# Moving one team's statistics, normalisation and weight splits between steps of a pipelined attention

**Trace summary.** One profiled execution on the slowest core, in us unless ns is written; L12 is line 12 of the kernel. 1 busy time (PEld: TensorE's weight loads), 2 busy tenths in 40 slices (PEclk: granted clock), 3 DMA queues, 4 the chain that ended last, 5 costly groups with the idle time before them and its releaser, 6 DMA issues. The chain is left out here.

```text
span 717.0 us, 16407 instructions
## 1 busy us (share of the span) xinstructions
PE 682.2 (95%) x6471; PEld 574.0 (80%) x6471; DVE 521.0 (73%) x1166; ACT 361.1 (50%) x700; POOL 333.9 (47%) x232
## 2 busy tenths in 40 slices
PE   8899999999999999999989999999897999999998
PEld 5678788876568999998867777777676887999998
DVE  5788888888866545432787898888888685948464
ACT  2122222126855646465658777787677253232323
POOL 2333333427955687863327887877685000000000
PEclk9999999999999999999999999999999999999999
DMA  9979000004972687733786797876530000000000
GB/s 304 365 247 55 27 27 27 27 26 123 229 195 78 198 222 215 218 86 79 159 168 149 163 189 153 185 171 152 127 74 2 2 2 14 1 27 1 26 14 27
DMA packets 67676, 81.57 MB, mean 114 GB/s; under 512 B 32930, under 2 KB 56066, under 8 KB 65266
## 3 DMA queue, kind: packets, MB, share of 16 engines
q1 hardware_dynamic: 64210, 72.68, 41.5%
q0 software_dynamic: 2816, 3.67, 2.9%
q10 hardware_dynamic: 576, 4.19, 1.4%
HBM read 60.45 MB, written 19.31 MB: 111 GB/s over the span
## 5 line engine op out<-in xcount | busy, mean ns | idle before, releaser
L2069 DVE TENSOR_REDUCE mx<-psum 112x2 f32<-112x750 f32 x128 | 115.1, 933 | 16.7 <-PE psum L2235 15.9
L1978 ACT ACTIVATE probs<-psum 125x448 f32<-125x448 f32 x192 | 91.9, 552 | 34.0 <-PE psum L2263 30.9
L1885 POOL TENSOR_TENSOR half_sum<-probs 125x896 f32<-125x896 f32 x30 | 62.5, 2085 | 28.6 <-ACT probs L1978 28.6
L899 PE MATMUL psum<-w_parts,c_parts 128*125 128x512 f32 x282 | 70.7, 402 | 1.8 <-DVE kv L655 1.8
L2263 PEld LDWEIGHTS psum<-qpk,kpk 128*128 128x128 bf16 x768 | 47.3, 99 | 24.6 <-ACT probs L1978 11.0
L2263 PE MATMUL psum<-qpk,kpk 128*128 128x112 bf16 x768 | 63.7, 215 | 2.8 <-ACT probs L1978 0.8
L2235 PE MATMUL psum<-kpk,qpk 96*128 96x375 bf16 x256 | 62.9, 328 | 2.9 <-DVE mx L2069 2.8
L1891 POOL TENSOR_TENSOR tile_sum<-half_sum,probs 125x896 f32<-125x896 f32 x30 | 62.7, 2090 | 6.0 <-issue 3.7
L899 PEld LDWEIGHTS psum<-w_parts,c_parts 128*125 128x125 f32 x282 | 51.4, 185 | 15.4 <-DVE kv L655 2.7
L1579 ACT ACTIVATE ctx_all<-psum,cols 128x448 f32<-128x448 f32 (+1 forms) x40 | 22.4, 561 | 80.9 <-PE psum L1745 80.9
L1551 POOL TENSOR_TENSOR rs<-ve,mhalf 112x4 f32<-112x4 f32 (+1 forms) x5 | 4.4, 886 | 108.1 <-DVE ve L1594 108.1
(11 more groups left out here) (259 smaller groups left out, 1628.3 us busy)
## 6 DMA issues: line engine op xcount, KB each, us to landing
we<-in_we SPq DMA_DIRECT2D x12, 1024.0 KB, 5.9
kparts_d<-kp SPq DMA_DIRECT2D x16, 562.5 KB, 5.2
kpk<-kparts_d SPq DMA_DIRECT2D x32, 281.2 KB, 4.3
ctx_all<-in_ctxT SPq DMA_DIRECT2D x16, 375.0 KB, 5.7
kpk<-kparts_d SPq DMA_DIRECT2D x32, 187.5 KB, 4.7
we<-in_we ACTq DMA_DIRECT2D x4, 1024.0 KB, 12.0
kpk<-kparts_d SPq DMA_DIRECT2D x32, 93.8 KB, 4.1
qparts_d<-qp SPq DMA_DIRECT2D x16, 168.0 KB, 4.1
```

What stands on the lines that cost most here:

```text
L899: ins = pe.matmul(banks[B_KV[t]][0:KT, :], parts_of[:, x, k, t * KT:(t + 1) * KT], w_parts[:, k, w], start=(k == 0 and (x, w) == SPLIT[0]) ...
L1885: pool.tensor_tensor(half_sum[:, m], probs[:, m, 0], probs[:, m, 1], ALU.add)\
L1978: act.activation(probs[:, m, t, g * HU * SQ:(g + 1) * HU * SQ], banks[B_ST[u % 3]][0:KT, 0:HU * SQ], ACT.Exp, scale=SCALE)\
L2069: dve.tensor_reduce(mx[:, n % 2, MAX_AT + 2 * j:MAX_AT + 2 * j + 2], psum[0:SQ, first:first + 2, 0:SK], AX.X, ALU.max)\
```

**Starting point.**

- median of 3 runs: 722.25 us (722.21 to 724.38)
- the profiled execution: its own time, its span: 718.8 us, 717.0 us
- PE / DVE / ACT / POOL busy over the span: 95% / 73% / 50% / 47%
- granted TensorE clock over the span: 0.995
- step 10 (end of its `add_x` less that of the step ahead): 10.92 us
- step 11: 15.01 us
- step 12: 11.12 us
- step 13: 11.55 us
- step 14: 11.27 us

**Task.**

```python
def _L1_xattn_ref(...):          # 16 heads of 16, per sequence
    scores = jnp.einsum('bhqd,bhkd->bhqk', Q, K) / scale
    weights = jax.nn.softmax(scores, axis=-1)
    attn = jnp.einsum('bhqk,bhkd->bhqd', weights, V)
    return attn @ Wo.T + bo

def _L1_ffn_ref(hidden_states, wi, bi, wo, bo, lora_A, lora_B, gate_w, gate_b):
    scores = jax.nn.softmax(logits, axis=-1)
    top_v, top_i = jax.lax.top_k(scores, TOP_K)      # 2 of 8 experts
    ...
        inter = hidden_states @ wi.T + bi + (hidden_states @ lora_A[e].T) @ lora_B[e].T
        h = jax.nn.relu(inter)
        expert_out = h @ wo.T + bo
        out = out + gate[..., None] * expert_out

x = x + _L1_xattn_ref(_layernorm(x), ctx_1024, ...)
x = x + _L1_ffn_ref(_layernorm(x), ...)
```

**Change tried.** The statistics of sequence 0 go to the end of step 8 and those of sequence 1 to the end of step 9; the variances (`team_variances`) to step 10 ahead of VectorE's third maximum; GpSimd's inverse root from step 11 to step 10. The normalisation (`team_rows`) goes from the end of step 14 to step 13, ahead of the third maximum, and TensorE's transposes of it from the head of step 15 into step 14, behind `shift_turn(15)`. ScalarE's high splits of steps 13 and 14 go from unit 2 to the end of the step, ahead of `spread_shift`; those of step 15 from unit 2 to unit 6, behind `gate_exp`. ScalarE copies the transposes at unit 0 of step 15, before at unit 1. VectorE's low splits of step 14 come one maximum earlier. `team_setup` is only given a name of its own, at the same place.

```diff
--- before.py
+++ after.py
@@ -70,7 +70,7 @@
 VALUES_AFTER = {0: (B - 3, B - 2), 1: (B - 1,)}
 STATS_AHEAD = 5
 WEIGHT_PARTS = 4 + 4 + 2 + 3
-SPLIT_FROM, TEAM_STATS = B - 3, B - 5
+SPLIT_FROM, TEAM_STATS, TEAM_ROWS = B - 3, B - 7, B - 3
 WIDE = 128
 SPREAD = (slice(0, 4), slice(4, 8), slice(8, 16))
 
@@ -1579,11 +1579,14 @@
         act.activation(relu1[:, f % 4, 0:c], banks[f % 4][:, 0:c], ACT.Relu, bias=bi[:, f:f + 1])\
             .then_inc(relu_done.sem, 1)
 
-    def team_statistics(dve, i):
-        f_stats.step(i)
-        for s, b in enumerate(TEAMS[i]):
-            ins = dve.bn_stats(st1[:, i % 2, s], x_all[:, b])
-        ins.then_inc(f_stats.next(), 1)
+    def batch_statistics(dve, i, s):
+        if s == 0:
+            f_stats.step(i)
+        ins = dve.bn_stats(st1[:, i % 2, s], x_all[:, TEAMS[i][s]])
+        if s + 1 == len(TEAMS[i]):
+            ins.then_inc(f_stats.next(), 1)
+
+    def team_variances(dve, i):
         dve.wait_ge(f_stats.sem, f_stats.count())
         dve.memset(waited_v[:], 0.0)
         for s, b in enumerate(TEAMS[i]):
@@ -1593,6 +1596,11 @@
         g = len(TEAMS[i])
         dve.tensor_scalar(ve1[:, i % 2, 0:g], mv1[:, i % 2, 0:g, 1], EPS, None, ALU.add)\
             .then_inc(fve_done.sem, 1)
+
+    def team_statistics(dve, i):
+        for s in range(len(TEAMS[i])):
+            batch_statistics(dve, i, s)
+        team_variances(dve, i)
 
     def team_normal(dve, i):
         dve.wait_ge(frs_done.sem, frs_done.at(i))
@@ -1896,7 +1904,7 @@
             if n + 1 < B:
                 add_tiles(n)
             ahead(n)
-            if n == TEAM_STATS:
+            if n == TEAM_STATS + 1:
                 inverse_root(pool, 0)
         inverse_root(pool, 1)
 
@@ -1980,21 +1988,23 @@
                     .then_inc(exp1_done.sem, 1)
                 if u == PAD_AFTER and n + 1 < B:
                     zero_padded(n + 1)
-                if u == 2 and n >= SPLIT_FROM:
-                    if n == SPLIT_FROM:
-                        act.wait_ge(w_in.sem, w_in.at(WEIGHT_PARTS, 0))
-                        for p in range(2):
-                            act.wait_ge(q_out[p].sem, q_out[p].at(PAIRS - 1))
-                    for k in SPLITS_OF[n]:
-                        split_high(act, k)
                 if n + 1 == B:
-                    if u == 1:
+                    if u == 0:
                         team_turned(act, 0)
                     if u == 4:
                         low_high(act, 0)
                     if u == 6:
                         gate_exp(act, 0)
+                        for k in SPLITS_OF[n]:
+                            split_high(act, k)
             if n + 1 < B:
+                if n == SPLIT_FROM:
+                    act.wait_ge(w_in.sem, w_in.at(WEIGHT_PARTS, 0))
+                    for p in range(2):
+                        act.wait_ge(q_out[p].sem, q_out[p].at(PAIRS - 1))
+                if n >= SPLIT_FROM:
+                    for k in SPLITS_OF[n]:
+                        split_high(act, k)
                 spread_shift(n + 1)
 
         spread_shift(0)
@@ -2100,14 +2110,7 @@
 
         def team_entry():
 
-            dve.wait_ge(vz_done.sem, vz_done.at(B - 1))
-            f_setup.step(0)
-            dve.tensor_scalar(neg_bi[:], bi, -1.0, None, ALU.mult).then_inc(f_setup.next(), 1)
-            dve.tensor_copy(bi_rep[:], spread(bi, 2, SQ)).then_inc(f_setup.next(), 1)
-            dve.tensor_scalar(poison[:], flags[:], 3e38, 3e38, ALU.mult, ALU.mult).then_inc(f_setup.next(), 1)
-            dve.wait_ge(f_setup.sem, f_setup.count())
-            dve.tensor_scalar(poison[:], poison[:], 0.0, None, ALU.mult).then_inc(f_setup.next(), 1)
-            dve.wait_ge(f_setup.sem, f_setup.count())
+            team_setup()
             turned_low(dve, 0)
             chosen(dve, 0, 0)
             add_x(B - 2)
@@ -2123,13 +2126,36 @@
                 .then_inc(bias_ready.sem, 1)
             team_statistics(dve, 1)
 
-        def team_ahead(n):
-
-            if n in (SPLIT_FROM + 1, SPLIT_FROM + 2):
+        def team_setup():
+
+            dve.wait_ge(vz_done.sem, vz_done.at(B - 1))
+            f_setup.step(0)
+            dve.tensor_scalar(neg_bi[:], bi, -1.0, None, ALU.mult).then_inc(f_setup.next(), 1)
+            dve.tensor_copy(bi_rep[:], spread(bi, 2, SQ)).then_inc(f_setup.next(), 1)
+            dve.tensor_scalar(poison[:], flags[:], 3e38, 3e38, ALU.mult, ALU.mult).then_inc(f_setup.next(), 1)
+            dve.wait_ge(f_setup.sem, f_setup.count())
+            dve.tensor_scalar(poison[:], poison[:], 0.0, None, ALU.mult).then_inc(f_setup.next(), 1)
+            dve.wait_ge(f_setup.sem, f_setup.count())
+
+        def at_end(n):
+
+            if n in (TEAM_STATS - 1, TEAM_STATS):
+                batch_statistics(dve, 0, n - TEAM_STATS + 1)
+
+        def before_third(n):
+
+            if n == SPLIT_FROM + 1:
                 for k in SPLITS_OF[n - 1]:
                     split_low(dve, k)
-            if n == TEAM_STATS:
-                team_statistics(dve, 0)
+            elif n == TEAM_STATS + 1:
+                team_variances(dve, 0)
+            elif n == TEAM_ROWS:
+                team_rows()
+
+        def for_last(n):
+
+            for k in SPLITS_OF[n - 1]:
+                split_low(dve, k)
 
         def team_rows():
 
@@ -2141,25 +2167,24 @@
         def step(n):
             more = n + 1 < B
             if not more:
-                team_ahead(n)
+                for_last(n)
                 invert_sums(n - 1)
                 normalise(n - 1)
                 team_entry()
                 return
             for j in range(1, H // 2):
-                if j == INVERT_AT:
-                    team_ahead(n)
-                    if n:
-                        invert_sums(n - 1)
-                        normalise(n - 1)
+                if j == 3:
+                    before_third(n)
+                if j == INVERT_AT and n:
+                    invert_sums(n - 1)
+                    normalise(n - 1)
                 two_max(n + 1, j)
             if n + 2 < B:
                 two_max(n + 2, 0)
             shifts(n + 1)
             if n:
                 add_x(n - 1)
-            if n + 2 == B:
-                team_rows()
+            at_end(n)
 
         for i in range(PAIRS):
             if i + 3 < PAIRS:
@@ -2342,13 +2367,14 @@
             shift_turn(n + 1)
             if n + 2 < B:
                 score(n + 2, 1)
+            else:
+                team_turn(pe, 0)
             if n:
                 out_product(n - 1, 1)
             weigh(n, 1, 0)
             weigh(n, 1, 1)
 
         def last_step(n):
-            team_turn(pe, 0)
             for u in range(UNITS):
                 transposed_scores(n, u)
                 if u == 0:
```

**Effect.** Change in run time: -1.1%.

The changed kernel takes 714.1 us (median, 713.34 to 714.52), the kernel before 722.23 us in the same comparison (719.09 to 724.38): a ratio of 0.989, 95% interval 0.9852 to 0.9928. That is 8.1 us less, twice what was predicted, and outside the range.

A forecast was written before the change was run, and what follows sets the result against it. It took TensorE and VectorE to leave almost no slack per step; -4.1 - 1.9 + 0.8 + 0.5 + 0.7 + 0.7 - 0.7 = -4.0 us gave 718.4 us, range 716.4 to 720.9.

The forecast's parts named there:

- Why the waits were there: Step 11: the team statistics' tiny scalar operation took 1.71 us, ending with GpSimd's addition; TensorE then sat 2.45 us.
- Step 11, priced at 4.1 us: Step 11, 15.01 us against 10.92: removing the statistics block returns 4.1 us, about 1.6 us of it clock loss.
- The last step, priced at 1.9 us: Head of the last step: normalisations move to step 13, transposes behind step 14's work, returning TensorE's 1.9 us wait.
- priced at 0.8 us for the two statistics: Ends of steps 8 and 9: two single statistics added, about 0.4 us each, paid at nearly their length.
- The variances, priced at 0.5 us: Step 10, ahead of the third maximum: GpSimd idle, so the tiny operation should not be held; costs 0.5 us.
- The normalisation and the splits in steps 13 and 14, priced at 0.7 us net: Steps 13 and 14: normalisations cost 0.7 us, splits 0.7 us in step 13, exponentials gain some 0.7 us.
- The other side, 726.5 us: Steps 10 and 13: GpSimd holds the moved operations again, 4.1 us each, ending at 726.5 us; slower given 0.04.

The follow-up runs named there:

- the statistics part alone: Kernel before with only the statistics, variances and inverse root at their new places (steps 8, 9, 10): 718.2 us, ratio 0.9948.

**Why the prediction was right in direction and half the size.**

**The main cause.** The kernel got faster because TensorE no longer waits for VectorE in two places, and because TensorE's clock no longer falls behind those waits. In step 11 of the second attention TensorE idled 2.45 us for the normalised sums, which VectorE made late; at the head of the last step it idled 1.90 us for VectorE's normalisation and then 1.11 us for ScalarE's copy of the transposes. After the change the wait of step 11 is gone, and 0.30 and 0.50 us are left at the head of the last step. At a full clock that is worth 2.5 us in step 11 (13.45 to 10.92 us) and, with the splits, 2.8 us in the last step (20.23 to 17.40), less 0.6 us added in steps 10, 13 and 14: 4.8 us.

The rest of the 8.1 us is clock. In profiles of kernels that kept a wait as it was, step 11 took 13.45 to 16.31 us, with 2.45 us of idle time each time, and the last step 20.23 to 23.88 us, with 1.89 or 1.90 us ahead of the transposes; the mean granted clock of the step went from 1.00 down to 0.79. The mean loss over those profiles is 1.5 us in step 11 (six of them) and 1.9 us in the last step (five, one of which, 24.15 us with 0.27 us more of idle time, counts less those 0.27), 3.4 us together. 4.8 + 3.4 = 8.2 us; that it meets 8.1 so closely is luck, since the losses in single profiles go from 0 to 3.7 us and the interval of the ratio allows 5.2 to 10.7 us.

The clock granted over the whole span, on record for every execution, says the same with more of them. Its mean is 0.9898 over 83 executions of the kernel before and 0.9957 over 11 of the changed one; what was missing, times the span, is 7.4 and 3.0 us. These 4.3 us are an upper bound of the clock's part, since a low clock costs nothing while TensorE waits: in the four steps at a low clock for which the same step was profiled at 1.00 too (15.01 us at 0.89 and 16.31 at 0.79 against 13.45; 21.69 at 0.92 and 23.88 at 0.79 against 20.23), this product is 11.8 us in all and the time paid was 9.5 us. By that share, an estimate, 3.5 us of the gain are clock. Among the 83 executions the 21 at 0.993 or more took 720.0 us in the mean, the 39 at 0.988 or less 724.2 us. And with the waits of the last step left but filled by matmuls that nobody reads the mean clock rose, from 0.9897 to 0.9928: it is the idle time that the clock falls behind. It still falls elsewhere, in the first profile of the changed kernel for instance to 0.50 from 378.7 to 382.1 us, ahead of all that the diff touches.

**Why the waits were there: right.** The prediction said that the tiny addition of epsilon in step 11, 1.71 us long, was held by an addition on GpSimd. Rewriting the two VectorE operations into a form with two tensor operands changed nothing (1.70 us; 722.44 us in all, a ratio of 0.9994). Moving the whole of the statistics 0.9 us earlier in the same step, to where GpSimd is idle, did: 0.17 us, and step 11 11.91 us at a full clock. Putting the normalisation of the changed kernel to where GpSimd surely adds made the loss anew: 3.58 us instead of 0.73, 3.08 us of idle TensorE, step 13 at 17.33 us instead of 11.83. It is a matter of the place in the step. The Trainium skill, SBUF — State Buffer, section "Who interferes with whom", has the rule: a VectorE instruction with two SBUF inputs, or in a mode that uses both pairs of ports, and a GpSimd instruction that reads SBUF exclude each other, and whichever begins first holds the shared ports for its whole instruction. The times of this case agree, those of the two-input form included; in which mode the one-input form ran is not shown by any run.

**Step 11, priced at 4.1 us: right, by the profile.** It fell from 15.01 to 10.92 us. But the 1.6 us of clock in it was one draw, by luck near the mean of 1.5 us: in other profiles with the same wait it was nothing, and 2.9 us.

**The last step, priced at 1.9 us: the step of the prediction that failed.** It fell by 4.29 us. The prediction gave back the 1.90 us that TensorE waited for the normalisation and stopped there. Missed were, first, the clock: behind the gates it was at 0.72 for 5.4 us, and the last step as a whole took 21.69 us where another execution of the same kernel took 20.23 at a full clock, so 1.5 us. The prediction had read the clock of step 11 and priced it, and had not read that of the last step. Second, the wait of 1.11 us for ScalarE's copy of the transposes, which fell to 0.50 us. Third, the splits moved out of ScalarE's way: alone they shortened the last step by 1.2 us, in part because GpSimd's addition then ended 1.1 us earlier against step 14's close and held the normalisation less; on top of the early normalisation they are worth 0.43 us there. In sum 1.5 us of clock, 2.4 us for the normalisation with its transposes and copies (20.23 to 17.82 us with that part alone, at a full clock), and 0.4 us of splits. The transposes' move, which the prediction counted as part of this, is worth nothing: with them back at the head of the last step it took the same 17.40 us.

**What was added, priced at 0.8 us for the two statistics: wrong, it is 0.** The 0.42 us of each stand ahead of a maximum behind which VectorE idled 0.44 us for TensorE's next scores; the idle time took them. The prediction read a step of 10.79 us of TensorE work in 10.92 us as having no slack at all, where the question is the slack at that place. With the statistics part alone steps 8 and 9 stayed at 10.93 us. The variances, priced at 0.5 us, cost 0.2. The normalisation and the splits in steps 13 and 14, priced at 0.7 us net, cost 0.4.

**The other side, 726.5 us, that the moved operations be held again: did not happen**, though the margin is small. The same normalisation took its own 0.73 us ahead of the third maximum and still ahead of the fourth, where it ended within 0.1 us of the addition's start; behind the inversion of the sums it took 3.58 us, and the kernel 719.5 us.

**The range.** 716.4 to 720.9 us rested on one profile of each wait. (The prediction's own sum, 4.0 us off 722.25, gives 718.25 us and not the 718.4 that it says; nothing hangs on that.) Its 4.0 us, with 1.5 us for the clock of the last step, 0.9 us for that step's other misses, 0.8 us for the free statistics and 0.6 us for what else was priced too high, give the 7.8 us that the steps show.

**What to carry to other kernels.**

Price a wait on TensorE by two terms, the idle time and the clock behind it, for every wait and not only for the one that shows most; ask for the granted clock of the stretch behind each, and treat it as a spread, not as a number. Some short VectorE operations on SBUF operands last until GpSimd's instruction that they meet has ended (1.71 us instead of 0.17); find where in the pipelined step GpSimd idles and put it there, since rewriting the operation may not free it. An idle time just behind the place where work goes in takes up its own length for nothing, even in a step where TensorE is 99% busy.

**What the runs showed of the hardware.**

- The granted clock fell behind idle times of 1.9 to 3.1 us in some executions and not in others: behind the same 2.45 us, step 11 had a mean of 1.00, 0.89 and 0.79. In the second profile of the kernel before, the 4.0 us behind the wait were at 0.50, the lower level (1.2 GHz), and the rest of the step at 0.68 in the mean:

```profile
506.00:510.00 4.00, 3.58 (x54) 2.43 (x54) 2.90 (x4) 1.48 (x3) 2.49 (x2) 0.50 0.33 57
510.00:514.45 4.45, 4.45 (x44) 3.27 (x44) 2.22 (x3) 0.90 (x3) 0.99 (x1) 0.68 0.15 40
```

- VectorE's statistics ran at 0.42 us while GpSimd added (begun at 490.14 us, inside an addition of 489.34 to 491.44 us, in the changed kernel), and the maxima and inversions out of PSUM at their usual 0.93 and 1.55 us. What was held: the addition of epsilon, the normalisation in both forms, and in the changed kernel's last step the low splits (1.15 us and 0.96 us instead of 0.68 and 0.41). The addition of epsilon ended at 503.59 us and GpSimd's at 503.56, the last normalisation with its place inside the inversion and normalisation of the sums at 527.43 us and GpSimd's at 527.28. That is 0.03 and 0.15 us behind, less than their own lengths when free (0.17 and some 0.4 us), so the end of the hold is known to some tenths of a us only.
- GpSimd's own short additions were stretched too. At the end of step 14 of the kernel before the first of two took 0.79 us and both together 2.47, so the second 1.73 us; one takes 0.74 us when alone. The first lay beside the second normalisation, the long one beside VectorE's two low splits, 0.68 and 0.41 us, neither of which was stretched:

```profile
548.29 2.47 POOL L1878 TENSOR_TENSOR xb<-x_all,rows 112x256 f32<-112x256 f32 x2
```

```profile
549.15 0.68 DVE L1534 TENSOR_TENSOR wi_first<-ctx_all,wi_first 128x512 fp32r<-128x512 f32 x1
549.75 0.41 DVE L1534 TENSOR_TENSOR lb_parts<-ctx_all,lb_parts 128x256 fp32r<-128x256 f32 x1
```
